# Layer 0's weights and bias columns moved to ScalarE's queue, its folding products moved behind the first batch

## The diff under test

The weights of layer 0 (256 KB) are no longer issued by SyncE as its third transfer but by ScalarE. The bias columns' transfer, which ScalarE issued as its first instruction, now stands behind the table load and the warming activation, and the weights behind it. The two folding products stand behind the product by Wn of the first batch instead of that by Wm. The spins at the start go from 12 to 10, and the 2 spins behind the first product by Wn are dropped.

```diff
-SPINS = {"fold": 12, "Mm": 0, "Mn": 2, "high": 0}
+SPINS = {"fold": 10, "Mm": 0, "Mn": 0, "high": 0}
...
                 sp.dma_start(core.x[:, b, :], a["x"][b]).then_inc(l0.x_loaded[b], 16)
-                if b == 0:
-                    sp.dma_start(l0.w_sb[:, :, :], a["l0_weights"]).then_inc(l0.w_loaded, 16)
...
-                if w == "Mm" and b == 0:
+                if w == "Mn" and b == 0:
                     pe_once.wait_ge(core.cols_loaded, 16)
                     pe.matmul(sc[2][:, 0:P], l0.Wl, l0.WoT, start=True, stop=True)
                     pe.matmul(sc[3][:, 0:1], l0.WoT, core.col("bl"), start=True, stop=True).then_inc(l0.folded, 1)
...
-            act.dma_start(core.cols[:, :], a["cols"]).then_inc(core.cols_loaded, 16)
-
             act_once.wait_ge(l0.made, 1)
             act.activation(core.warm[:, :], core.half[:, :], ACT.Exp)
+            act.dma_start(core.cols[:, :], a["cols"]).then_inc(core.cols_loaded, 16)
+            act.dma_start(l0.w_sb[:, :, :], a["l0_weights"]).then_inc(l0.w_loaded, 16)
             act_once.wait_ge(core.cols_loaded, 16)
```

## The computation

```python
def _L0_xattn_ref(x_c, x_s, Wn, bn, Wm, bm, Wl, bl, Wo, bo):
    Mn = _conv1x1(Wn, bn, _inorm(x_c))      # einsum('oc,bct->bot') + bias
    Mm = _conv1x1(Wm, bm, _inorm(x_s))
    A = softmax(einsum('bct,bcs->bts', Mn, Mm))
    Ml = _conv1x1(Wl, bl, x_s)
    Mo = einsum('bcs,bts->bct', Ml, A)
    return _conv1x1(Wo, bo, Mo) + x_c
# layer 1: grouped-query attention + layernorm; layer 2: gated attention on the normed context
# layer 3: attention over context and tokens, rmsnorm, MLP 512 -> 2048 -> 512
```

## Where the time went without the edit

| what | value |
|---|---|
| time, median of 3 runs | 396.13 us (396.03 to 396.79) |
| the profiled execution | 397.34 us |
| its span, slowest core (the eight: 393.6 to 395.5 us) | 395.5 us |
| busy share PE / DVE / ACT / POOL | 96% / 65% / 58% / 60% |
| PE share of the chain that ended last | 78% |
| ScalarE's table load | 1.18 to 2.46 us |
| its warming activation | 2.48 to 2.68 us |
| issue of the bias columns' transfer | at 0.75 us |
| issue of the transfer of layer 0's weights | at 1.64 us |

### Its profile

The page is one execution under the profiler, slowest core; times in us unless marked ns, Lnnn a source line. Parts: engine busy times, 40 slices in busy tenths (PEclk is TensorE's granted clock), DMA queues, the critical chain, the costliest instruction groups (busy, mean ns, idle before and its releaser), DMA issues.

```text
span 395.5 us, 8690 instructions; the slowest of 8 cores (393.6 to 395.5 us)
## 1 busy us (share of the span) xinstructions
PE 378.3 (96%) x3184; PEld 319.1 (81%) x3184; DVE 256.5 (65%) x1030; ACT 229.5 (58%) x762; POOL 236.4 (60%) x221
## 2 busy tenths in 40 slices
PE   8799998799998998999999999989999999999997
PEld 6457795598887997798898789977779998888886
DVE  4888648998989788656434744666883798731312
ACT  3687629999888966858446657677673531201100
POOL 2486866989674549879224529777876866650000
PEclk9999999999999999999999999999999999989999
DMA  7814363323310002633301002220412033500002
GB/s 211 249 52 91 101 155 112 102 62 131 84 31 27 2 2 68 177 110 106 103 2 56 0 2 65 69 86 8 74 55 89 19 108 106 161 0 0 2 0 106
DMA packets 9657, 29.46 MB, mean 74 GB/s; under 512 B 1168, under 2 KB 1552, under 8 KB 9616
## 3 DMA queue, kind: packets, MB, share of 16 engines
q1 hardware_dynamic: 9472, 28.91, 25.8%
q10 hardware_dynamic: 144, 0.02, 0.0%
HBM read 27.87 MB, written 1.05 MB: 73 GB/s over the span
## 4 chain that ended last, share of the span: by engine, by line
PE 78%; DVE 7%; POOL 6%; ACT 5%; issue 4%
PE t_mm L85 14%; PE t_mm L87 14%; PE t_mm L86 14%; PE t_mm L886 8%; PE t_sc L876 4%; PE t_o L896 4%; PE t_sc L85 3%; PE t_sc L87 3%; PE t_sc L86 3%; POOL t_probs L1369 3%; POOL w_lo L178 3%; PE t_o L930 3%; ACT t_probs L1065 2%; PE t_mm L810 2%; PE t_mm L763 1%
## 5 line engine op out<-in xcount | busy, mean ns | idle before, releaser
L1369 POOL TENSOR_TENSOR t_probs<-t_probs,t_recip 128x512 f32<-128x512 f32 x96 | 102.3, 1069 | 63.7 <-DVE t_recip L1217 63.0
L178 POOL TENSOR_TENSOR w_lo<-stage,w_hi 128x512 fp32r<-128x512 f32 x74 | 97.5, 1337 | 25.6 <-DVE w_hi L171 20.1
L1065 ACT ACTIVATE t_probs<-t_masked,t_neg_max 128x128 f32<-128x128 f32 (+1 forms) x256 | 106.1, 420 | 6.5 <-DVE t_neg_max L1210 4.0
L1210 DVE CUSTOM_DVE_ANT_0 t_masked<-t_sc,mask 128x128 f32<-128x128 f32 (+1 forms) x256 | 67.2, 319 | 9.2 <-issue 9.1
L85 PE MATMUL t_mm<-turned_hi,w_hi 128*128 128x256 f32 x240 | 70.9, 296 | 0.6 <-DVE turned_lo L1156 0.6
L87 PE MATMUL t_mm<-turned_hi,w_lo 128*128 128x256 f32 x240 | 67.8, 283 | 0.0
L86 PE MATMUL t_mm<-turned_lo,w_hi 128*128 128x256 f32 x240 | 67.8, 282 | 0.0
L886 PE MATMUL t_mm<-identity,t_probs 128*128 128x128 f32 x384 | 58.1, 278 | 6.5 <-POOL t_probs L1369 5.3
L886 PEld LDWEIGHTS t_mm<-identity,t_probs 128*128 128x128 f32 x384 | 43.2, 141 | 20.1 <-POOL t_probs L1369 10.5
L1049 ACT ACTIVATE t_probsT<-t_mm 128x512 f32<-128x512 f32 x62 | 36.8, 594 | 31.9 <-PE t_mm L886 31.8
L1065 ACT ACTIVATION_READ_ACCUMULATOR t_probs<-t_masked,t_neg_max 128x1 f32 x256 | 49.2, 192 | 0.0
(11 more groups left out here) (175 smaller groups left out, 801.6 us busy)
## 6 DMA issues: line engine op xcount, KB each, us to landing
stage<-in_weights SPq DMA_DIRECT2D x37, 512.0 KB, 3.8
stage<-in_ctxT SPq DMA_DIRECT2D x4, 512.0 KB, 4.8
t_rows<-in_rows SPq DMA_DIRECT2D x2, 768.0 KB, 6.1
l_c_sb<-in_ctx SPq DMA_DIRECT2D x4, 256.0 KB, 6.1
x_cur<-in_x SPq DMA_DIRECT2D x4, 256.0 KB, 6.1
t_r<-in_ctx SPq DMA_DIRECT2D x2, 512.0 KB, 6.3
out<-t_probsT SPq DMA_DIRECT2D x3, 256.0 KB, 2.1
t_r<-in_rows SPq DMA_DIRECT2D x1, 512.0 KB, 6.7
```

Source lines behind the costliest of these rows:

```text
L178: pool.tensor_tensor(lo, source(self.stage(n)), as_f32(hi), ALU.subtract).then_inc(self.lo_done, 1)
L1065: last = act.activation(probs[:, t % RING, cols], masked[:, t % RING, cols], ACT.Exp, scale=-1.0, bias=neg_max[:, t % RING, n:n + 1], accu ...
L1210: last = dve.tensor_tensor_reduce(out=masked[:, t % RING, cols], in0=sc[t % TOGETHER][:, cols], in1=mask, scale=-1.0, scalar=-MASKED, op0= ...
L1369: pool.tensor_tensor(p, p, recip[:, t % RING, 0:H].unsqueeze(2).to_broadcast([P, H, BANK // H]), ALU.mult).then_inc(scaled, 1)
```

## Timing with the edit

The edit hardly moved the run time (+0.15%).

| | before | changed |
|---|---|---|
| time, median of 22 runs each | 396.05 us | 396.60 us |
| ratio of the runs, 95% interval | 1 | 1.0015 (1.0009 to 1.0021) |
| the profiled execution | 397.34 us | 397.47 us |
| its slowest core, the eight | 395.5 us, 393.6 to 395.5 | 395.7 us, 393.3 to 395.7 |
| median of the eight cores | 394.45 us | 394.0 us |

The last two lines of the table, of one execution each, hint at where to look: the middle core of the changed kernel is faster than that of the kernel before, and the slowest is slower. The time is that of the slowest.

A forecast was written before the change was run, and what follows sets the result against it. VectorE's chain was taken to bound the start, mostly TensorE's waits after the first 20 us, left alone. Terms -0.3 (batch 1), -0.15 (first context), +0.05 (late weights) gave about -0.4 us: 395.7 us, range 394.9 to 396.7.

The forecast's parts named there:

- the pace of the first products: First products by Wm and Wn: the sum has no slow-clock term; 1.2 GHz appears only as a way to lose.
- an earlier second batch: VectorE before batch 1's statistics: 256 KB out of SyncE's queue closes its 0.29 us wait; -0.3 us.
- an earlier first context: VectorE's 3.52 us wait at the start: bias columns no longer travel beside it; 0 to 0.3 us, summed as -0.15.
- late weights: First product's start: weights come 0.4 to 0.8 us behind 6.98 us, nearly all absorbed by room and folding; +0.05 us.
- the strongest rival: TensorE start: 20 passes end at 5.8 us, idle keeps 1.2 GHz; 397.2 us; slower by over 0.2% given 0.15.
- The room of 0.7 us: First Mn: its high part ends at 10.11 us, 0.7 us before its low part starts, so late weights mostly fit.
- When the weights are issued: ScalarE's queue: issue after warming, about 2.7 to 3.1 us instead of 1.64, landing at 7.4 to 7.8 us.
- The bias columns out of the first context's way: First context's load at the start: without the columns beside it, 0 to 0.3 us of VectorE's 3.52 us wait goes.
- The folding products: Between the Wm and Wn products: moving them frees about 0.2 us, where there is room anyway.

## Looking back

### Why the prediction was wrong

**Main cause.** The change cut the identity products that keep TensorE busy before its first input ("spins") from 12 to 10, two passes each, and so TensorE does one or both of the first two real products, by Wm and by Wn, at 1.2 GHz on some cores. In the changed kernel the first then took 2.05 to 2.08 us where it took 1.10. Over all profiled executions, those of kernels with one part of the change alone among them, one of the two took over 1.5 us on 16 of 40 cores with 10 spins and on none of 24 with 12. The metric is the slowest core, so a few such cores are enough: with both kernels on one chip the mean over all cores was 393.78 us before and 393.80 after, and the mean of the slowest core 394.43 against 394.79. With the spins alone put back into the changed kernel the ratio to the kernel before was 0.9995 (0.9983 to 1.0007), against 1.0015 (1.0009 to 1.0021) for the change; measured again elsewhere the change came to 1.0008 (0.9998 to 1.0017). So the slow products are shown by the traces, and that they make the loss by the spans of the cores; the times alone, of a difference this small, only point the same way.

The passes themselves show how. In the slow pace each but the first begins 212 to 215 ns behind the one before, in the fast about 111. On 14 of the 24 cores with 24 passes the first 20 were all slow, and on 26 of the 40 with 20. The first reading of the granted clock, where the trace has one, stands with 24 passes between 4.38 and 7.75 us, on 8 cores behind 6.90; with 20 passes it stands between 4.45 and 6.90 us on 26 cores and at 10.70 to 17.30 on seven, and nowhere between. Behind 24 passes TensorE reached full pace before or within the first product on all 24 cores; behind 20 all-slow passes, which end at 6.17 us, it sometimes reached it only behind both products, or within the second. That made 10 of the 16. On the other 6 the clock had risen and fell again, behind 2.13 to 2.96 us of idle.

**What it takes beside it.** A slow first product puts a core about 1 us back, and how far behind the others that leaves it depends on what else delays it. On the slowest core of the changed kernel that was the weights' transfer. Issued by ScalarE at 1.43 to 1.48 us, the weights landed between 4.5 and 7.2 us later, on one core at 8.64 us; issued by SyncE at 1.64, 4.7 to 6.2 us later. Over all profiled executions they landed behind 8.0 us on 5 of 40 cores from ScalarE's queue and on none of 24 from SyncE's. On that slowest core TensorE idled for 2.96 us, the granted clock, already up, fell to 0.50 for 3.4 us, and the core was at the mark (the second transposes of the probabilities, behind which the cores take the same time) at 21.75 us. In the same execution a core whose first product began late (8.25 us) at full pace was there at 19.83, three with slow products begun at 6.80, 6.98 and 7.55 us at 20.05, 20.21 and 20.58, and the latest core of the kernel before at 20.30. With the weights alone put back in SyncE's queue, and the spins still cut, the longest idle was 1.66 us, two cores were slow but early, and the ratio was 0.9997 (0.9985 to 1.0008).

In the kernel before with only its spins cut it was the folding products, which there stand between the two slow products: three cores were slow, the latest was at the mark at 21.62 us, and the slowest core took 395.61 us in the mean against 395.09 of the kernel before on that chip, at a ratio of 1.0008 (0.9994 to 1.0022). So the cut spins can cost as much as the whole change without the moved weights. How the 0.55 us of the change divide between the pace and the late landing stays open.

**The direction: wrong.** I forecast 395.7 us, a gain of 0.4, and it was 396.6, a loss of 0.55. The time lies within the range of 394.9 to 396.7 us, by 0.1 us, and the change within 0.2%, as I thought likeliest; neither makes up for the sign.

**The step that failed: the pace of the first products.** The sum had -0.3 us for an earlier second batch, -0.15 for an earlier first context and +0.05 for late weights, and nothing for the clock: it let the first products run at full pace. The prediction named this way to lose, spins that end at 5.8 us with idle behind them and products 0.85 us longer each at 1.2 GHz. It was set at 397.2 us, as the strongest rival, and kept out of the likeliest case. What the runs showed is near it: the first product took 0.95 to 0.98 us more on the four slow cores, the second 0.57 to 0.82. But the condition, over 1.5 us of idle, held on one of the four only; another had stood idle for 0.64 us, and a core with 2.08 us of idle was fast. The spins ended at 6.17 us, not 5.8, on the seven cores whose passes were all slow. What should have moved it into the sum was in the trace before: 24 passes in 5.09 us are 212 ns each, so that the engine was at its slow pace through nearly all of them (all but the last three), and the next products at full pace. The step up lay within the last of those passes or, on other cores, just behind, and four passes fewer cut into that very margin.

The Trainium skill, in "TensorE: Matmul & The Clock Gate", section "Part 1: The HAM clock gate (the "warmup" mystery)", says of this clock that "the default state is throttled, and activity releases the throttle". The traces agree: the same product took 2.08 us behind 20 passes and 1.10 us behind 24. They also show that the release comes at a moment of its own on each core, since 4 of the 8 cores behind 20 passes were fast.

**One core was read for eight.** The room of 0.7 us that I counted between the end of Mn's high part and the start of its low part, the start of the first product at 6.98 us and the landing of the weights 4.7 us behind their issue all came from the slowest core of the trace before. That core was the slowest because of a granted clock of 0.992 later on; its start, 19.54 us to the mark, was among the earlier ones (19.04 to 20.30). On the eight cores the weights landed 4.7 to 6.2 us behind their issue, the worst 1.5 us above the figure in the sum.

**When the weights are issued: wrong, and by luck harmless.** I took 2.7 to 3.1 us for the issue of the weights, behind the end of ScalarE's warming activation. ScalarE's queue issued the columns at 1.01 us and the weights at 1.43, during the table load of 0.74 to 2.02 us; the order in the program did not hold them back. So the weights came 0.2 us sooner to the queues, not 1.1 to 1.5 later. What they lost was on the way: they landed at 7.05 us in the mean of the eight cores before and at 7.18 after, and at 7.81 and 8.64 at the latest.

**The earlier second batch: right, and measured.** I counted on 0.3 us from the second sequence (batch 1) once the weights no longer stood ahead of it. Its statistics began at 8.31 us in the mean of the eight cores before and at 8.02 after. On one chip, in the changed kernel with all its spins and in the one with only the weights back in SyncE's queue, they began at 8.21 and 8.49.

**The bias columns out of the first context's way: right, and given back.** The first context's statistics began at 3.99 us in the mean before and at 3.67 after, the 0.3 us that I had put as the most. On one chip it was 4.10 us with the columns first, and 3.64 to 3.78 in three kernels with them behind. But those of x began at 5.02 us in both. Before, they followed 1.02 us behind the context's on all eight cores; after, on four cores VectorE stood waiting for x. Core 6 after, timeline:

```profile
5.30 0.69 DVE L1112 BATCH_NORM_STATS2 l_stats<-x_cur 128x6 f32<-128x512 f32 x1 [0.82 <-issue]
```

This delay of x, with over 1.2 us between the two starts, was seen on 23 of 48 cores in the six profiled executions of kernels whose program has the columns' issue behind the warming activation, the one with the weights back in SyncE's queue among them, and on none of the 16 in the two that issued them first. So it goes with the columns' transfer and not with the weights' queue or the spins. The Trainium skill, in "DMA: Bandwidth & Descriptors", section "Queues, rings and completion order", says that a DMA engine takes turns between the queue rows that have work; that agrees with small packets that slow whichever load of SyncE they run beside, the context before and x after.

**The folding products: the sign right, the size too small.** I put the folding products between the two first products at 0.2 us. At full pace they take 0.37 us between the two products (1.30 us from start to start with them, 0.93 without), not 0.2; at 1.2 GHz 0.65 us. With them put back behind Wm in the changed kernel the ratio was 1.0033 (1.0017 to 1.0048), against 1.0015 (1.0009 to 1.0021) for the whole change: by the middle values the loss would have been over twice as large without this part, though the intervals overlap slightly.

### What to carry to other kernels

Filler work that holds a clock up is sized by where the clock rises on the latest of all cores, not by when the next input is due on one; look in the trace at the durations of the filler's passes and of the first product behind it, on every core. When a program's time is that of its slowest core, find a mark behind which all cores take nearly the same time (here 374 us from the second transposes, where the granted clock does not fall later) and compare its mean and its latest value: a change can leave the first alone and spoil the second. And a transfer moved to a second queue is not sooner there by itself (here it was issued 0.2 us sooner and landed 0.1 us later in the mean); count what runs beside it, and what it then runs beside.

### What the runs showed of the hardware that was not expected

- The granted clock is printed as 1.00 from the start of the span on, also where the spin passes follow each other at 213 ns and the product behind them takes 2.08 us. The trace has no reading there; its first one is that of the rise, at 10.70 us on a core whose first products, from 7.55 us on, were slow. A fall behind a rise was recorded (0.50 from 8.5 to 11.9 us on one core). The starting pace has to be read from durations.
- ScalarE issued two transfers at 1.01 and 1.43 us that stand in the program behind an activation which began at 2.04 us, and whose table load ran from 0.74 to 2.02 us. The order in the program did not make the issues wait for either.
- Idle alone did not decide the pace: behind 24 passes and 1.71 us of idle the product took 1.13 us, behind 20 passes and 2.08 us of idle 1.12 us on one core, behind 20 passes and 0.64 us of idle 2.05 us on another. The clock of the first two had risen before the product, at 5.05 and 6.48 us by the trace's first reading; for the third the trace has none.
